# Scores in pairs on TensorE, each unit of maxima behind a pair, the weighted values behind the first

### What does this kernel compute?

```python
q = (xn @ Wq).reshape(B, T, 16, 16)
k = jnp.repeat((xn @ Wk).reshape(B, T, 4, 16), 4, axis=2)
v = jnp.repeat((xn @ Wv).reshape(B, T, 4, 16), 4, axis=2)
scores = jnp.einsum('bqhd,bkhd->bhqk', q, k) * 0.25
weights = jax.nn.softmax(scores, axis=-1)
s = jnp.einsum('bhqk,bkhd->bqhd', weights, v).reshape(B, T, 256) @ Wo
g = _silu(_L0_ffn_ref(xn, ...))
return x + s * g
```

### What was edited?

In each step the order on TensorE of one batch's loop is altered; the work itself, the other engines' programs, and the number of banks stay as they are. Before, the order of a plain step is: score 0, maxima unit, score 1, weighted values, score 2, maxima unit, score 3. After it is: score 0, score 1, maxima unit, weighted values, score 2, score 3, maxima unit. In a step with a turn the second unit stands, before and after, in the next step behind its score 0; the turn stays behind the weighted values.

```diff
                     late = has_maxima(hs, last) and kt > 0 and turns(hs, kt - 1, first, last)
-                    second = None if turns(hs, kt, first, last) else 2
+                    second = None if turns(hs, kt, first, last) else 3
                     for j in range(PER_GROUP):
                         scores(SLOTS * b + s, g, half, kt, j, s)
                         if j == 0 and late:
                             maxima.max_scores(pe, (g + 1) % GROUPS, half, 2 * kt - 1, base + at, at)
                             at += 1
-                        if j in (0, second) and has_maxima(hs, last):
-                            maxima.max_scores(pe, (g + 1) % GROUPS, half, 2 * kt + (j > 0), base + at, at)
+                        if j in (1, second) and has_maxima(hs, last):
+                            maxima.max_scores(pe, (g + 1) % GROUPS, half, 2 * kt + (j > 1), base + at, at)
                             at += 1
                         if j == 1:
                             if s >= LAG or not first:
                                 weighted_values(b, s - LAG)
```

### What does the profiler show before the change?

One profiled execution on the slowest core, in us unless ns is written; L12 is line 12 of the kernel. 1 busy time (PEld: TensorE's weight loads), 2 busy tenths in 40 slices (PEclk: granted clock), 3 DMA queues, 4 the chain that ended last, 5 costly groups with the idle time before them and its releaser, 6 DMA issues.

```text
span 3630.6 us, 72683 instructions
## 1 busy us (share of the span) xinstructions
PE 3442.2 (95%) x21955; PEld 1193.7 (33%) x21955; DVE 3020.3 (83%) x3541; ACT 2471.9 (68%) x4770; POOL 424.4 (12%) x393
## 2 busy tenths in 40 slices
PE   7999999979999999999999999999999999999997
PEld 4555555522322222222222222222223232323232
DVE  5555555589898989898989898989898999999994
ACT  2434433438786868786868686878787778777876
POOL 3444444400000000000000000000000000000000
PEclk9999999979999999999999999999999999999999
DMA  3222222311120202021212111121212121212110
GB/s 98 81 81 81 84 85 82 93 45 48 25 65 20 71 18 67 23 62 25 60 25 59 36 49 54 31 60 25 60 25 60 26 59 26 59 29 57 34 37 12
DMA packets 278518, 184.96 MB, mean 51 GB/s; under 512 B 114560, under 2 KB 271488, under 8 KB 278144
## 3 DMA queue, kind: packets, MB, share of 16 engines
q1 hardware_dynamic: 278144, 180.34, 18.2%
HBM read 120.46 MB, written 58.72 MB: 49 GB/s over the span
## 4 chain that ended last, share of the span: by engine, by line
PE 59%; DVE 10%; issue 7%; ACT 3%; ACTq 0%; DVEq 0%; DMA 0%; POOLq 0%; POOL 0%; SPq 0%
PE psum L859 25%; PE psum L847 17%; PE psum L123 10%; DVE minus_max L152 6%; PE psum L887 3%; PE psum L871 2%; ACT o_sum L947 2%; DVE o_norm L977 1%; DVE inv_sum L974 1%; PE psum L878 1%; DVE y_b L998 1%; ACT probs L956 1%; PE psum L130 1%; DVE o_norm_t L988 1%; ACTq L955 0%
## 5 line engine op out<-in xcount | busy, mean ns | idle before, releaser
L956 ACT ACTIVATE probs<-psum 128x512 f32<-128x512 f32 x4096 | 2137.4, 603 | 682.7 <-PE psum L847 680.0
L152 DVE TENSOR_REDUCE minus_max<-psum 128x1 f32<-128x1024 f32 x2048 | 2388.1, 1218 | 98.7 <-PE psum L123 80.4
L847 PE MATMUL psum<-q_stack,k_stack 50*128 50x512 f16 x4096 | 1183.3, 386 | 60.5 <-issue 40.2
L859 PE MATMUL psum<-probs,v_ones 128*32 128x512 f32 x8192 | 1104.3, 611 | 11.1 <-ACT o_sum L947 2.5
L123 PE MATMUL psum<-k_stack,q_stack 48*128 48x512 f16 x4096 | 1008.3, 390 | 81.0 <-DVE y_b L998 18.1
L847 PEld LDWEIGHTS psum<-q_stack,k_stack 50*128 50x128 f16 x4096 | 290.5, 94 | 1010.3 <-ACT probs L956 804.0
L1051 POOL TENSOR_TENSOR y_b<-y_b,x_b 128x1024 f32<-128x1024 f32 x32 | 75.5, 2358 | 2814.2 <-DVE y_b L998 2814.2
L123 PEld LDWEIGHTS psum<-k_stack,q_stack 48*128 48x128 f16 x4096 | 223.2, 94 | 522.7 <-DVE minus_max L152 310.1
L442 DVE SCALAR_TENSOR_TENSOR h_t<-psum,silu_gate 128x512 f32<-128x512 f32 x192 | 132.7, 691 | 225.2 <-ACT silu_gate L673 225.2
L564 PE MATMUL psum<-xn_high,w_half 128*128 128x512 f16 x768 | 293.0, 381 | 7.8 <-issue 7.8
L564 PE MATMUL psum<-xn_low,w_half 128*128 128x512 f16 x768 | 292.7, 381 | 0.0
(11 more groups left out here) (75 smaller groups left out, 1552.8 us busy)
## 6 DMA issues: line engine op xcount, KB each, us to landing
q_stack<-q_parts SPq DMA_DIRECT2D x768, 64.0 KB, 2.4
x_t<-x SPq DMA_DIRECT2D x32, 512.0 KB, 4.4
q_parts<-parts SPq DMA_DIRECT2D x64, 256.0 KB, 2.1
gate_rows<-gate_t SPq DMA_DIRECT2D x32, 512.0 KB, 3.1
x_b<-x SPq DMA_DIRECT2D x16, 1024.0 KB, 8.0
gate_b<-gate_rows SPq DMA_DIRECT2D x16, 1024.0 KB, 10.4
out<-y_b SPq DMA_DIRECT2D x15, 1024.0 KB, 5.6
k_stack<-k_parts SPq DMA_DIRECT2D x384, 32.0 KB, 2.2
```

Of the source, the lines that this page charges most:

```text
L152: self.nc.vector.tensor_reduce(self.minus_max[:, half, unit:unit + 1], self.psum[:, bank:bank + 2].rearrange("p a n -> p (a n)"), AX.X, AL ...
L847: pe.matmul(psum[:, n % S_BANKS], maxima.k_stack[rows, g, kt * P:(kt + 1) * P], maxima.q_stack[rows, g, half, HEAD_AT[j]], start=True, sto ...
L859: ins = pe.matmul(psum[32 * j:32 * j + 32, O_BANK], maxima.v_ones[:, g, kt], probs[:, kt % NR, HEAD_AT[j]], start=(kt == 0), stop=(kt == K ...
L956: nc.scalar.activation(probs[:, kt % NR, j], psum[:, (PER_GROUP * s + j) % S_BANKS], ACT.Exp, scale=SCORE_SCALE).then_inc(exp_done, 1)
```

### How fast was the old version?

| what | value |
|---|---|
| median of 3 runs | 3631.63 us (3631.42 to 3632.29) |
| the profiled execution, its own time | 3632.4 us |
| its span in the profile | 3630.6 us |
| mean granted clock of TensorE | 0.985 |
| busy, TensorE matmuls (PE) | 3442.2 us (95%) |
| busy, VectorE (DVE) | 3020.3 us (83%) |
| busy, ScalarE (ACT) | 2471.9 us (68%) |
| chain that ended last: PE, DVE, issue, ACT | 59%, 10%, 7%, 3% |

### What was expected?

The prediction took a loop through TensorE and ScalarE to bound a plain step, 2.39 us growing to about 2.60; about 170 us lost less some 22 given back made +148 us, so 3780 us, range 3725 to 3815 us.

### Did it help?

New time over old: 1.0432, so slower.

| what | before | after |
|---|---|---|
| median | 3631.96 us (3631.42 to 3633.10, 4 runs) | 3786.17 us (3779.87 to 3803.86, 4 runs) |
| ratio to before, 95% interval | | 1.0432 (1.0396 to 1.0468) |
| the profiled execution, its own time | 3632.4 us | 3803.86 us |
| its span | 3630.6 us | 3802.1 us |
| mean granted clock of TensorE | 0.985 | 0.975 |

The kernel is 154 us slower.

A forecast was written before the change was run, and what follows sets the result against it.

The forecast's parts named there:

- a loop through both engines: Plain step: score 2, its exponential, next score 1, weighted values; 0.42 + 0.65 + 0.32 + 0.99, about 2.39 us.
- its pass: First unit of maxima, put between score 1 and the weighted values: 0.22 us, giving about 2.60 us a plain step.
- The sum: Whole kernel: about 170 us lost over 126 half-steps with maxima, some 22 us given back, about +148 us.
- Placing scores 2 and 3 side by side: Behind the weighted values: shortens nothing, as score 2 stands first in both orders; VectorE then waits more.
- Steps in which another wait ends near the same time: Steps where the output copy or a VectorE wait ends nearby: pay 0.07 to 0.13 us, not the full 0.21 us.
- A part was to be given back at the long turns: Where the unit waits for VectorE, score 1 runs meanwhile: saves 0.2 us in about four steps a batch, some 22 us.
- The rival: TensorE passes set the step: five become four, about 0.07 us less a step, near 3560 us; chance of faster 0.08.
- The two large terms: Whole kernel: about 170 us lost over 126 half-steps with maxima, and some 22 us given back at long turns.

### Why was the prediction right?

The direction, the mechanism and the size held: 3780 us was forecast, within 3725 to 3815, and 3786 us was measured. The main cause of the loss is a unit of maxima (two matmuls side by side, one pass of 0.22 us) that now stands between score 1 and the weighted values: with only this unit moved the kernel took 3789 us, against 3631 us.

- The prediction held that a plain step is bounded by a loop through both engines: score 2, its exponential, the next step's score 1 (which needs the bank that this exponential frees), the weighted values, and score 2 again, 2.39 us. This is the main point, and it was shown. With only the exponential of score 2 cut to half its columns (half of that head's weights are then missing), the changed kernel's step fell from 2.61 to 2.40 us and its time from 3786 to 3601 us, though ScalarE was idle 0.54 us in every step and no work of TensorE or VectorE had gone.
- The unit of maxima was forecast to add its pass to each turn of the loop, for 2.60 us a step; 2.61 us was measured. Before, that unit ran while score 1 waited for ScalarE, so it cost nothing.
- The sum had no term for the second unit, which now stands behind score 3. That was right: with it alone moved the kernel took 3633 us, against 3631 us.
- Placing scores 2 and 3 side by side was held to shorten nothing, since score 2 stands first behind the weighted values in both orders. That held: with the new order of the scores kept and the first unit put ahead of score 0, the time was 3624 us, against 3630 us for the kernel before, and the plain step was 2.39 us. The 0.2% gained came from one other step, the one behind the turn of maxima (2.48 to 2.39 us).
- Steps in which another wait ends near the same time were to pay 0.07 to 0.13 us. Measured were 0.06 us (output copy), 0.13 (behind the turn of maxima) and 0.13 (turn of outputs). The five others paid 0.21 to 0.22 us. Together that is 1.41 us a half-step, where 1.3 to 1.4 was forecast.
- A part was to be given back at the long turns (eight transposes or the output projection), where score 1 now runs during the wait for VectorE: 0.2 us in each of four steps a batch. Measured were 0.21 to 0.23 us (one such step went from 6.64 to 6.42 us).
- The rival was that TensorE's passes set the step, so that five single ones would become four and the step shorter. The step grew by 0.22 us instead. The count did not even fall: scores 0 and 1 stand side by side in the new order, but score 1 waited for ScalarE and started 0.62 us behind score 0. What rules the rival out is the halved exponential, which left every pass of TensorE in place and took 0.21 us off the step.

The two large terms were each a little small, and their errors offset each other. The forecast had about 170 us lost and 22 us given back, which is 148 us. The measured steps make 126 x 1.41 = 178 us lost and 15 x 1.66 = 25 us given back, which is 153 us. That the median of the runs comes so near is in part luck, as two things were not in the sum. The stretch at half clock behind a batch boundary is longer at some boundaries of the changed kernel: its fastest run (3779.87 us, mean clock 0.984, where the kernel before had 0.985) lies on the forecast, its slowest (3803.86 us, 0.975) 24 us above. And the runs scatter by 24 us, where those of before scatter by 2 us.

TensorE kept its written order. In the plain step of the changed kernel score 1 stood waiting for ScalarE until 1598.16 us, and the unit of maxima behind it started at 1598.25, though its place in the ring had been free since VectorE's reduction ended at 1597.49. The Trainium skill says the same, in "TensorE: Matmul & The Clock Gate", "Step-by-step: what each phase is for": weight loads may be pulled ahead, the matmuls themselves stay in program order. The trace agrees with it.

TensorE's matmuls were busy for 95% of the span before the change, and still the time was set by a loop in which ScalarE had 0.65 of 2.39 us. The Trainium skill, "Perfetto Trace Analysis", "Identifying the Most-Contended Engine", warns that TensorE's matmul busy share is not a good measure of how near it is to its limit. This case agrees.

### What carries over to other kernels?

Where two engines hand buffers to each other in turn, write the loop down link by link from one step of the timeline before moving anything: here a unit of matmuls was free while it stood where TensorE waited for the loop, and cost its whole pass of 0.22 us one place further on, between the awaited score and the next link. A busy share of 95% on one engine and an idle gap of 0.33 us a step on the other did not say which of the two limits; the starts of consecutive links, each within 0.06 us of the end of the last where the engine changes, did. When units for a ring of two buffers are moved later in only some of the steps, count them at the border between the two orders. With both units moved behind scores 2 and 3 in the plain steps alone, three units came between two rounds of weighted values at each such border, the step there took 3.47 us, 1.08 us above a plain one, and the kernel took 3853 us, with the average rate unchanged.

### What did the runs show of the hardware that was not expected?

Once a batch, where the loop over batches turns, TensorE stands idle for about 3 us in both kernels (3.33 and 3.28 us at the two boundaries below); behind it the granted clock falls. Busy time by stretch before the change (stretch, length, PE, PEld, DVE, ACT, POOL busy, granted clock, DMA share, GB/s):

```profile
1296.00:1299.00 3.00, 0.47 (x4) 0.00 (x0) 1.70 (x2) 1.08 (x2) 0.00 (x0) 1.00 0.06 14
1299.00:1302.00 3.00, 2.20 (x12) 0.49 (x12) 1.22 (x1) 1.08 (x2) 0.00 (x0) 0.75 0.04 11
1302.00:1305.00 3.00, 3.00 (x20) 0.69 (x16) 1.54 (x2) 1.98 (x4) 0.00 (x0) 0.68 0.00 0
1305.00:1308.00 3.00, 2.91 (x23) 0.74 (x19) 3.00 (x3) 2.58 (x6) 0.00 (x0) 1.00 0.25 62
```

And after the change, in its profiled execution:

```profile
1326.00:1329.00 3.00, 0.14 (x2) 0.13 (x2) 0.84 (x1) 0.48 (x1) 0.00 (x0) 0.92 0.07 14
1329.00:1332.00 3.00, 3.00 (x14) 0.52 (x15) 1.23 (x1) 1.08 (x2) 0.00 (x0) 0.50 0.04 11
1332.00:1335.00 3.00, 3.00 (x16) 0.54 (x12) 2.06 (x2) 2.06 (x4) 0.00 (x0) 0.50 0.00 0
...
1338.00:1341.00 3.00, 3.00 (x14) 0.57 (x14) 1.84 (x4) 1.12 (x4) 0.00 (x0) 0.50 0.48 110
1341.00:1344.00 3.00, 3.00 (x19) 0.56 (x16) 2.30 (x3) 2.22 (x5) 0.00 (x0) 0.81 0.45 117
```

At this boundary of before, TensorE was at the lower of its two levels (1.2 GHz, 0.50 in the column) for some 3 to 4 us, which is 0.75 and 0.68 as means of two stretches of 3 us. At this one of after it was there for more than 12 us, in which a step took 4.12 us and the matmuls' records fill TensorE throughout. It is not so at every boundary: at the next one of the same execution three stretches of 3 us from 1519 us on, behind the idle time, had 0.61, 0.82 and 1.00, and the steps took 3.69, 2.61 and 2.81 us. What decides how long it stays is open. A lower busy share over the whole span does not decide it alone: the kernel with both units moved late is slower still (3853 us, TensorE 90% busy, against 91% in the changed kernel) and kept a mean clock of 0.984 to 0.985 in its runs. Over the four runs of the changed kernel the time goes with the mean clock: 3779.87 us at 0.984, 3783.49 at 0.983, 3788.85 at 0.981, 3803.86 at 0.975.

Also, four exponentials of 603 ns each, back to back, take 2.06 us and not 2.41 in the timeline of a plain step: consecutive ones overlap, so they start 0.49 us apart ((2.06 - 0.60) / 3). The loop, though, waits for the end of one and pays the full 0.60 us.
